# The last step of the delta-rule layer laid out around the first feed-forward products, and four weight turns moved behind the second batch's gates

## The diff under test

The last step (head 15, batch 3) is no longer issued by the step functions; its calls are written out, interleaved with the turns of the hidden rows and the first gate and up products. On TensorE `pe_solve(..., 2)` of step 3 now stands behind `pe_gate_up(0, 0)`, and `pe_o` and batch 2's `pe_f` behind `pe_gate_up(0, 1)`. On ScalarE `act_y(..., 1)` and batch 2's `act_ots` stand ahead of `place_h(1)`, and step 3's squares behind the gates of products 0 and 1. On VectorE batch 1's norm comes ahead of step 3's `dve_og`. Layer 1's four weight turns (16 transposes in 4 groups, and 4 copies by ScalarE) leave step 3 and stand behind the first four gate and up products of batch 1, in banks 4 and 5.

```diff
             def pe_turn_w1(j, i):
-                bk = prep_bank(j)
+                bk = bank[4 + i % 2]
+                wait(nc.tensor, "prep", j - 1 if i >= 2 else 0)
+                wait(nc.tensor, "ots", NG)
+                wait(nc.tensor, "acc", NG)
                 wait(nc.tensor, "w1_in", 64)
...
# pe_before_ot, pe_step, act_before_ots, act_step: the calls for pieces 9 to 12 are taken out
# pe_gate_up, pe_ln_turn: wait for "prep" 9 in place of 13
...
             # dve_behind
-                if b >= 2:
-                    ln_norm(nc.vector, 1, b - 2)
+                if b == 2:
+                    ln_norm(nc.vector, 1, 0)
...
             # TensorE
-                for kh in range(1, NKH):
+                for kh in range(1, NKH - 1):
                     steps(pe_step, kh, kh % 2)
+                for b in range(B - 1):
+                    pe_step(NKH - 1, 1, b)
+                pe_solve(NKH - 1, 1, B - 1, 0)
                 pe_ln_turn(0)
+                pe_solve(NKH - 1, 1, B - 1, 1)
+                pe_ot(NKH - 1, 1, B - 2, 2 * NG)
                 pe_ln_turn(1)
-                for m in range(2):
-                    pe_gate_up(0, m)
+                pe_gate_up(0, 0)
+                pe_solve(NKH - 1, 1, B - 1, 2)
+                pe_gate_up(0, 1)
+                for c in range(NC):
+                    pe_o(NKH - 1, 1, B - 1, c)
+                for c in range(NC):
+                    pe_f(NKH - 1, 1, B - 2, c)
                 pe_ot(NKH - 1, 1, B - 1, 2 * NG)
                 pe_gate_up(0, 2)
...
                 for b in range(1, B):
                     for m in range(HT):
                         pe_gate_up(b, m)
+                        if b == 1 and m < 4:
+                            pe_turn_w1(9 + m, m)
                     if b == 1:
                         pe_ln_turn(3)
-                        wait(pe, "ots", NG)
-                        wait(pe, "acc", NG)
+                        pe.wait_ge(sem("prep"), 13)
...
             # ScalarE
+                act_y(NKH - 1, 1, B - 1, 0)
                 place_h(0)
+                act_ogn(NKH - 1, 1, B - 2)
+                act_y(NKH - 1, 1, B - 1, 1)
+                act_ots(NKH - 1, 1, B - 2)
                 place_h(1)
-                act_ogn(NKH - 1, 1, B - 1)
                 act_gate(0, 0)
                 act_gate(0, 1)
+                act_ss(NKH - 1, 1, B - 1)
+                act_ogn(NKH - 1, 1, B - 1)
                 act_ots(NKH - 1, 1, B - 1)
...
             # VectorE
-                for m in range(3):
-                    dve_hact(0, m)
+                dve_r2(NKH - 1, 1, B - 1)
+                ln_norm(dve, 1, 1)
+                dve_og(NKH - 1, 1, B - 1)
+                dve_hact(0, 0)
+                dve_hact(0, 1)
+                dve_acc(NKH - 1, 1, B - 2)
+                dve_behind(NKH - 1, B - 1, chf)
+                dve_hact(0, 2)
                 dve_acc(NKH - 1, 1, B - 1)
```

More of the change, by code:

```diff
@@ L497, in pe_gate_up @@
                 if n == 0:
-                    wait(nc.tensor, "prep", 13)
+                    wait(nc.tensor, "prep", 9)
                     wait(nc.tensor, "silu_z", NG)
@@ L545, in pe_before_ot @@
                     pe_turn_down(8, 2)
-                else:
-                    for j in range(9, 12):
-                        pe_turn_w1(j, j - 9)
             def pe_behind_solve(kh, b):
@@ L615, in pe_step @@
                     pe_o(kh, p, b, 1)
-                    if kh == NKH - 1 and b == B - 1:
-                        pe_turn_w1(12, 3)
                     pe_f(*last, 0)
@@ L737, in act_turned_w1 @@
                 wait(nc.scalar, "prep_mm", j + 1)
-                nc.scalar.activation(wT1[:, i].rearrange("p k d -> p (k d)"), bank[j % 3][:], ACT.Copy,
+                nc.scalar.activation(wT1[:, i].rearrange("p k d -> p (k d)"), bank[4 + i % 2][:], ACT.Copy,
                                      scale=-HS if i == 0 else 1.0).then_inc(sem("prep"), 1)
@@ L759, in act_before_ots @@
                     act_turned_down(8, 2)
-                else:
-                    for j in range(9, 12):
-                        act_turned_w1(j, j - 9)
             def act_step(kh, p, b):
@@ L810, in act_step @@
                         act_silu_z(*vz)
-                    if kh == NKH - 1 and b == B - 1:
-                        act_turned_w1(12, 3)
                     act_ss(kh, p, b)
@@ L1412, in _ @@
                 steps(act_step, 0, 0)
-                for kh in range(1, NKH):
+                for kh in range(1, NKH - 1):
                     steps(act_step, kh, kh % 2)
+                for b in range(B - 1):
+                    act_step(NKH - 1, 1, b)
                 def place_h(b):
                     ln_place(act, 1, b, 0, 3, 4, dst=hT2)
+                act_y(NKH - 1, 1, B - 1, 0)
                 place_h(0)
+                act_ogn(NKH - 1, 1, B - 2)
+                act_y(NKH - 1, 1, B - 1, 1)
+                act_ots(NKH - 1, 1, B - 2)
                 place_h(1)
-                act_ogn(NKH - 1, 1, B - 1)
                 act_gate(0, 0)
                 act_gate(0, 1)
+                act_ss(NKH - 1, 1, B - 1)
+                act_ogn(NKH - 1, 1, B - 1)
                 act_ots(NKH - 1, 1, B - 1)
@@ L1429, in _ @@
                         act_gate(b, m)
+                        if b == 1 and m < 4:
+                            act_turned_w1(9 + m, m)
                     if b == 1:
@@ L1514, in _ @@
                 for kh in range(1, NKH):
-                    for b in range(B):
+                    for b in range(B - 1 if kh == NKH - 1 else B):
                         dve_step(kh, kh % 2, b)
                         dve_behind(kh, b, chf)
-                for m in range(3):
-                    dve_hact(0, m)
+                dve_r2(NKH - 1, 1, B - 1)
[6 more added lines that the diff above has]
+                dve_hact(0, 2)
                 dve_acc(NKH - 1, 1, B - 1)
```

## What the kernel has to compute

```python
h = _layernorm(x) * (1 + ca) + sa
x = x + ga * _L0_attn_ref(h, ...)       # q,k,v,z; conv; silu; per token: S = S*a + k (v - S k) b; o = S q
                                        # og = o * silu(z); rms norm of og; @ W_out
h = _layernorm(x) * (1 + cb) + sb
x = x + gb * _L0_ffn_ref(h, ...)        # down(silu(gate(h)) * up(h)), 704 hidden rows, dequantised weights
h = _layernorm(x) * (1 + ca1) + sa1
x = x + ga1 * _L1_attn_ref(h, ...)      # softmax(q k^T) v @ wo.T with wq, wk, wv, wo 256 x 256
h = _layernorm(x) * (1 + cb1) + sb1
x = x + gb1 * _L1_ffn_ref(h, ...)
```

## Where the time went without the edit

| what | value |
|---|---|
| median of 2 runs | 1333.66 us (1330.33 to 1336.99) |
| the profiled execution | 1332.57 us; its span 1330.5 us |
| mean granted TensorE clock, share of full | 0.954 |
| busy PE / DVE / ACT / POOL | 1194.7 / 926.2 / 828.2 / 743.9 us |
| PE busy, 1120 to 1132 us | 8.67 of 12 us |
| PE busy, 1132 to 1142 us | 7.49 of 10 us |
| PE busy, 1142 to 1200 us | 58.00 of 58 us |

### Its profile

How to read it: one execution, slowest core, us unless ns; L and a number is a source line. 1 busy time by engine, 2 the same in 40 slices (tenths; PEclk the granted TensorE clock), 3 DMA queues, 4 the chain that set the end, 5 groups by cost and what they waited for, 6 DMA issues and landing times. The chain is left out here.

```text
span 1330.5 us, 30469 instructions
## 1 busy us (share of the span) xinstructions
PE 1194.7 (90%) x10744; PEld 1015.5 (76%) x10744; DVE 926.2 (70%) x2304; ACT 828.2 (62%) x2289; POOL 743.9 (56%) x1187
## 2 busy tenths in 40 slices
PE   6798998999999999999999999999998787999986
PEld 6697887878777888878788888787876776776754
DVE  5776776787778787878787877877775332435864
ACT  6334666666676767666676766666666445326983
POOL 2284757585857667576757585858585601102401
PEclk9766999999999999999999999999999879999998
DMA  5212133304040403131212222131305030002000
GB/s 169 65 48 59 52 83 30 100 12 106 6 109 5 107 18 94 25 87 35 78 36 75 44 70 54 58 78 35 67 6 147 10 91 28 0 0 68 2 9 24
DMA packets 143430, 72.82 MB, mean 55 GB/s; under 512 B 116744, under 2 KB 132624, under 8 KB 141360
## 3 DMA queue, kind: packets, MB, share of 16 engines
q1 hardware_dynamic: 143280, 70.89, 21.2%
HBM read 57.06 MB, written 13.78 MB: 53 GB/s over the span
## 5 line engine op out<-in xcount | busy, mean ns | idle before, releaser
L1011 POOL TENSOR_TENSOR tmp<-Dm,Tn 64x31 f32<-64x31 f32 (+15 forms) x496 | 260.8, 526 | 91.6 <-DMA Dm<-blk_in_scratch 56.3
L1014 POOL TENSOR_TENSOR Tn<-Tn,tmp 64x31 f32<-64x31 f32 (+15 forms) x496 | 286.1, 577 | 38.9
L823 DVE SCALAR_TENSOR_TENSOR cv<-bank,cw,cv 128x255 f32<-128x255 f32 (+2 forms) x384 | 155.2, 473 | 81.7 <-ACT cv L629 81.7
L987 POOL TENSOR_TENSOR ro<-ss,mhalf 128x4 f32<-128x4 f32 x64 | 65.1, 1017 | 243.3 <-ACT junk L691 206.6
L823 DVE SCALAR_TENSOR_TENSOR cqk<-bank,cw,cqk 128x255 f32<-128x255 f32 (+2 forms) x384 | 154.8, 472 | 9.9 <-ACT cqk L629 9.9
L454 PE MATMUL bank<-wo,OTs 128*128 128x256 f32 x512 | 136.6, 401 | 11.6 <-ACT OTs L722 11.6
L883 DVE SCALAR_TENSOR_TENSOR BP<-bank,cj,E 128x512 f32<-128x512 f32 (+1 forms) x256 | 142.8, 611 | 2.5 <-DVE cj L868 0.3
L691 ACT ACTIVATE junk<-og 128x129 f32<-128x129 f32 x256 | 79.8, 312 | 95.1 <-issue 78.4
L887 DVE TENSOR_TENSOR R<-Vs,bank 128x256 f32<-128x256 f32 x64 | 27.0, 421 | 139.5 <-PE bank L420 139.4
L454 PEld LDWEIGHTS bank<-wo,OTs 128*128 128x128 f32 x512 | 92.0, 195 | 26.2 <-ACT OTs L722 15.0
L699 ACT ACTIVATE ogn<-og,ro 128x128 f32<-128x128 f32 x256 | 81.9, 398 | 30.8 <-POOL ro L987 30.8
(11 more groups left out here) (210 smaller groups left out, 3481.3 us busy)
## 6 DMA issues: line engine op xcount, KB each, us to landing
rvz<-in_L_attn_W_qkvz SPq DMA_DIRECT2D x16, 512.0 KB, 5.1
x<-alpha_scratch SPq DMA_DIRECT2D x8, 1024.0 KB, 6.3
alb<-alpha_scratch SPq DMA_DIRECT2D x7, 1024.0 KB, 6.3
rqk<-in_L_attn_W_qkvz SPq DMA_DIRECT2D x16, 256.0 KB, 2.6
wo<-in_L_attn_W_out SPq DMA_DIRECT2D x16, 256.0 KB, 5.5
blk_in_scratch<-BP SPq DMA_DIRECT2D x256, 16.0 KB, 1.5
tinv_scratch<-Tn SPq DMA_DIRECT2D x32, 128.0 KB, 2.2
tinv_t_scratch<-Tt SPq DMA_DIRECT2D x32, 128.0 KB, 2.2
```

What stands on the lines that cost most here:

```text
L823: nc.vector.scalar_tensor_tensor(d, bk[:, t * T:(t + 1) * T - s], cw[p][:, first + t, TAPS - 1 - s:TAPS - s], d, ALU.mult, ALU.add).then_i ...
L987: nc.gpsimd.tensor_tensor(ro[b % 2][:], ss[b % 2][:], mhalf[:, 0:4], ALU.pow).then_inc(sem("ro"), 1)
L1011: pool_step_done(nc.gpsimd.tensor_tensor(t, Dm[:, j, j + 1:BLK].unsqueeze(2).broadcast_to([SLOTS, r, c]), Tn[:, j, 0:c].unsqueeze(1).broad ...
L1014: pool_step_done(nc.gpsimd.tensor_tensor(Tn[:, j + 1:BLK, 0:c], Tn[:, j + 1:BLK, 0:c], t, ALU.subtract), kh * NTS + 2 * j + 4)
```

## On the chip

The kernel now needs 0.71% more time.

The changed kernel takes 1339.48 us (median of 19 runs, 1333.22 to 1348.61) against 1330.14 us for the kernel before (18 runs, 1324.89 to 1336.99). The ratio is 1.0071, with a 95% interval from 1.0051 to 1.0091: slower by 6.8 to 12.1 us (0.51% and 0.91% of 1330.14). The profiled execution took 1338.66 us, its span 1336.6 us, at a mean granted clock of 0.950 (0.954 before).

A forecast was written before the change was run, and what follows sets the result against it. The prediction took TensorE to bound the kernel behind the last step. It summed 1.7 (moved turns) + 1.3 (later turn) + 1.5 (clock) to about 4.5 us, less a little for batch 3's overlap, giving 1337.5 us, range 1331 to 1343.

The forecast's parts named there:

- nothing idle behind the step: TensorE from 1142 to 1200 us: never idle, so step 3's turn of the scaled outputs and work added behind it count.
- The moved turns: Behind batch 1's gates: sixteen transposes at full clock, with nothing idle to hide in, add 1.7 us.
- The longer chain: In the last step: the new order runs one after another, so step 3's turn starts near 1140 us, 1.3 us later.
- Its terms up to the end of the output products: From batch 1's turn near 1126.9 us: 1.7, 0.5, 2.1, 1.8 and 1.6 us, ending at about 1134.8 us.
- The chain from there to the turn: Last step, after the output products at about 1134.8 us: squares through scaling, step 3's turn starting near 1140 us.
- batch 2's projection would cover only half of the last wait: Ahead of step 3's turn: batch 2's projection covers only half of TensorE's last wait.
- The clock: First products and some work after the wait ahead of step 3's turn at 1.2 GHz: another 1 to 2 us.
- The way to a faster kernel: Last step: early norm, clock holds, products fill the 2.85 and 1.10 us waits; step ends 3 us sooner, about 1332 us.

## Afterwards

### Why the prediction was right in its direction and short in its size

The main cause of the loss is the new order of the last step, acting through TensorE's clock. Solve 2 was put behind the first gate and up products, so that ScalarE got to the hidden rows of batch 1 late and TensorE waited 1.96 us for them; the output products were put behind both pairs of gate and up products, so that TensorE waited 3.10 us for the last step's scaled outputs; and it ran much of the work around those waits at 1.2 GHz. Moving solve 2 alone ahead of the products took the first wait away and 4.08 us off the step (22.78 to 18.70 us); the second wait stayed, at 3.09 us. With the new order alone, the weight turns left in the step, the loss was 5.85 us; with the turns moved alone, 3.79 us; with both, 7.17 us.

The loss in the stretches that the change touches is 7.17 us (52.45 to 59.62 us, from the last step's first solve to batch 2's first gate product); everything behind them is equal within 0.01 us a stretch. It splits in three, by versions of both kernels whose waits in the last step were filled with useless transposes, so that the granted clock was 1.00. From the last step's first solve to batch 1's first gate product the changed kernel took 40.37 us, and 35.50 with its waits filled; the kernel before took 34.96 us, and 34.33 with its waits filled. Batch 1 took 19.25 and 17.49 us:

| part | how it is worked out | us |
|---|---|---|
| low clock, beyond what the kernel before lost | (40.37 - 35.50) - (34.96 - 34.33) | 4.24 |
| four weight turns in batch 1 | 19.25 - 17.49 | 1.76 |
| the step's new layout at full clock | 35.50 - 34.33 | 1.17 |

The rows point the same way as the first: the first three pairs of gate and up products of batch 0 took 2.80, 3.41 and 3.31 us in place of 1.80, 1.73 and 1.73, together 4.26 us. The third line is what is left of two things: solve 2's place, worth 2.48 us at full clock (33.02 us with it ahead and the waits filled, against 35.50), and the rest of the layout, with the weight turns gone from the step, which gained 1.31 us (33.02 against 34.33).

Point by point:

- That TensorE has nothing idle behind the step, so a delay of the last step's turn of the outputs and anything added later both count in full: right. In the 17.59 and 19.25 us stretches it is busy throughout, and the end moved with them.
- The moved turns were forecast at 1.7 us where they went and measured 1.76. Taking them out of the step was taken to cost nothing, as they filled a wait at a low clock. That missed: with only the turns moved, the step grew by 2.03 us (19.11 to 21.14), its granted clock falling from 0.91 to 0.76. They had helped to hold the clock: the turn behind them came 0.82 us sooner, and the work from there on took 3.3 us longer.
- The longer chain through solve 2, Y, the outputs' copy and the placing of batch 1's rows was forecast to bring the last turn of outputs 1.3 us later. It came 3.67 us later; at full clock in both kernels it is 1.12 us (19.60 against 18.48). The mechanism was right. Its terms up to the end of the output products add to 1134.6 us, 0.2 less than was written, which is 15.0 us behind the first solve; at full clock they ended at 14.60. The chain from there to the turn was forecast at 5.2 us and took 5.00. So at full clock the turn came 0.8 us sooner than forecast (19.60 against 20.4), and only 0.49 us later than in the kernel before as it ran (19.11); that the difference at full clock is near the forecast 1.3 is in part luck.
- The clock was the term that was mis-sized: 1 to 2 us forecast, 1.5 in the sum, 4.24 measured. I counted the first products and some work behind the last wait; the trace shows 1.2 GHz on all of the first gate group and part of its up group, on the whole second pair, and on nearly all of the third.
- That batch 2's projection would cover only half of the last wait: right in kind, and short in its share. The wait was 5.0 us from the end of the output products; the projection filled about 1.9 and left 3.10.
- The way to a faster kernel, waits of 2.85 and 1.10 us filled by products: it did not come about. The wait of 1.10 us went, and one of 1.87 us for batch 1's norm; that of 2.85 became 1.86 and 0.37 around batch 0's turn, and 1.71, 1.96 and 3.10 us were new: 9.00 us of waits in the step against 5.82. With solve 2 ahead and the waits filled the three stretches took 52.27 us, level with the kernel before (52.45) but not below it with its own waits filled (51.82): the new layout is then 1.31 us ahead in the step and the stretch behind it, and the moved turns take 1.76 us back.

That the forecast time of 1337.5 us lies close to the measured 1339.48 us is in part luck: it started from 1333.66 us, the median of two runs, and with 18 runs the kernel before has 1330.14 us. The forecast growth was 3.8 us, the measured one 9.4 us (6.8 to 12.1). The stretches show 7.17 us, inside that interval; no stretch of the two traces shows the rest, and the interval allows that there is none.

The page "TensorE: Matmul & The Clock Gate" of the Trainium skill, section "What's actually happening", says that the array's clock stands at one of two levels, 1.2 or 2.4 GHz, by how busy TensorE has lately been. The groups agree: 1.71 us from start to start against 0.87. The section "HAM oscillation — how this bites in real kernels" of the same page of the Trainium skill gives the remedy of arranging the work so that TensorE stays at the high level. In these runs useless transposes in the waits, and not an arrangement, held it there, and that was worth 4.87 us in the changed kernel and 0.63 us in the kernel before.

### What to carry to other kernels

Before moving a short instruction behind a long one on the busiest engine, list what another engine does once it has the short one's result, and what the busy engine needs from that engine next: here 0.45 us of solve stood behind 2.8 us of products and cost 4.08 us. Price new waits of TensorE also with the work behind them at half clock, not by their length alone: here that came to 4.87 us. And ask what work that fills a wait does for the clock, even where it looks free: with the weight turns taken out the step had less to do and grew by 2.03 us.

### What the runs showed of the hardware

- The clock fell after waits that were each short, none over 1.86 us. In the changed kernel the waits ahead of the first spell were 1.86, 0.37 and 1.71 us; the first gate group then ran at 1.91 us. One step earlier in the same trace, waits of 1.37 and 0.98 us left the groups behind them at full clock (0.61 us for four matmuls of 128 by 128).
- The fall need not come with the wait. With solve 2 put ahead of the first gate product, the group right behind the wait of 3.09 us showed 1.13 us, nearly full clock, and the next 1.91.
- The scatter of the whole time lies ahead of the step. The work ahead of it is the same in all kernels, yet solve 0 of the last step began at 1110.17, 1118.49, 1119.56 or 1130.42 us, and the granted clock of the first 100 us was from 0.75 to 0.85. The two do not go together: the traces with 1110.17 and 1130.42 us both had 0.80 there. The later one also had a lower clock from 200 to 250 us (0.90 against 1.00) and from 800 to 1000 us (0.97 against 1.00); what sets these spells stays open. The stretches behind batch 1 agree within 0.01 us in the traces of before and after. The same page of the Trainium skill, in "What's actually happening", says that the number of matmuls at the low level at a kernel's start varies between runs of the same kernel; the granted clocks of the first 100 us vary too. For a change this small, equal stretches tell more than the total.
